# Two weighted graph layers closed in one block with node sums by tile, and the last dense tile of four attention layers turned and mixed between late items

## The edit

In the weighted layers `blend_and_norm` replaces the row of blocks and `node_sum`. One block holds the work of VectorE, ScalarE and TensorE. The blend is one scalar_tensor_tensor for each tile, and TensorE adds each tile to the node sum as it comes. Centring goes by groups of five tiles, ScalarE squares each group, and TensorE adds the squares by tile. The subtraction of the blend stands ahead of VectorE's wait for the exponential, and a root of one column stands ahead of the squares on ScalarE.

In the attention layers the flips, copies and mixes of the last dense tile stand inside the loop over the remaining quads: one quarter of the tile ahead of each of the four items. The item that was added up behind them is added up ahead of them. The counts of flips and mixes run by turns instead of by tiles, and the wait for the dense sums stands where it did, behind the loop.

```diff
@@ -1903,19 +1903,72 @@
             pool_did.did(G.memset(run_max[:, :, :], UNSET))
             pool_did.need(pool, pool_did.n)
 
-        def node_sum(src):
-
+        def blend_and_norm(sums, We, skip, gate, gate2, gamma, beta):
+            exp_at, squared_at, rooted_at = scalar_did.n + 1, scalar_did.n + 2, scalar_did.n + 3 + GROUPS
+            summed_at, squares_at = tensor_did.n + 1, tensor_did.n + 2
+            group = lambda t3, g: t3[:, g * GROUP:(g + 1) * GROUP, :]
+            gate_known, blended, centred = [], [], []
+            mean, rstd = col[:, 2, :], col[:, 3, :]
             with nc.Block(no_gpsimd_drain=True) as block:
+                @block.vector
+                def _(dve):
+                    vec_op(V.tensor_scalar(qe[:, :, :], sums[:, :, :, C], 1e-30, None, ALU.max))
+                    vec_op(V.reciprocal(qe[:, :, :], qe[:, :, :]))
+                    vec_op(V.tensor_tensor(heads_of(tb[:, :, :]), spread(We.rearrange("p (h c) -> p h c", h=HEADS), 1, T),
+                                           spread(sums[:, :, :, C + 1], 3, C), ALU.mult))
+                    vec_op(V.tensor_tensor(heads_of(tb[:, :, :]), heads_of(tb[:, :, :]), sums[:, :, :, 0:C], ALU.add))
+                    vec_op(V.tensor_tensor(heads_of(ta[:, :, :]), heads_of(tb[:, :, :]), spread(qe[:, :, :], 3, C), ALU.mult))
+                    vec_op(V.tensor_tensor(tb[:, :, :], ta[:, :, :], spread(col[:, 0, :], 1, T), ALU.mult))
+                    vec_op(V.tensor_reduce(gate, tb[:, :, :], X, ALU.add))
+                    vec_op(V.tensor_tensor(gate, gate, gate2, ALU.add))
+                    gate_known.append(vector_did.n)
+                    vec_op(V.tensor_tensor(tb[:, :, :], skip, ta[:, :, :], ALU.subtract))
+                    scalar_did.need(dve, exp_at)
+                    vec_op(V.tensor_scalar(gate, gate, 1.0, None, ALU.add))
+                    vec_op(V.reciprocal(gate, gate))
+                    for t in range(T):
+                        blended.append(vector_did.did(V.scalar_tensor_tensor(
+                            out=tb[:, t, :], in0=tb[:, t, :], scalar=gate[:, t:t + 1], in1=ta[:, t, :],
+                            op0=ALU.mult, op1=ALU.add)))
+                    tensor_did.need(dve, summed_at)
+                    vec_op(V.tensor_scalar(mean, ps[:, 0, 0:D], 1.0 / N, None, ALU.mult))
+                    for g in range(GROUPS):
+                        centred.append(vector_did.did(V.tensor_tensor(group(ta, g), group(tb, g), spread(mean, 1, GROUP),
+                                                                      ALU.subtract)))
+                    scalar_did.need(dve, rooted_at)
+                    vec_op(V.reciprocal(rstd, rstd))
+                    vec_op(V.tensor_tensor(rstd, rstd, gamma, ALU.mult))
+                    vec_op(V.tensor_tensor(ta[:, :, :], ta[:, :, :], spread(rstd, 1, T), ALU.mult))
+                    vec_op(V.tensor_tensor(ta[:, :, :], ta[:, :, :], spread(beta, 1, T), ALU.add))
+                    vec_op(V.scalar_tensor_tensor(out=h_all[:, :, :], in0=ta[:, :, :], scalar=0.0, in1=h_all[:, :, :],
+                                                  op0=ALU.max, op1=ALU.add))
+
+                @block.scalar
+                def _(act):
+                    vector_did.need(act, gate_known[0])
+                    scalar_did.did(A.activation(gate, gate, ACT.Exp, scale=-1.0))
+                    scalar_did.did(A.activation(rstd[:, 0:1], eps_ln[:, 0:1], ACT.Sqrt))
+                    for g in range(GROUPS):
+                        vector_did.need(act, centred[g])
+                        scalar_did.did(A.activation(group(tb, g), group(ta, g), ACT.Square))
+                    tensor_did.need(act, squares_at)
+                    scalar_did.need(act, scalar_did.n)
+                    scalar_did.did(A.activation(rstd, ps[:, 1, 0:D], ACT.Sqrt, bias=eps_ln[:, 0:1], scale=1.0 / N))
+
                 @block.tensor
                 def _(pe):
-
-                    nc.tensor.matmul(ps[:, 0, 0:D], valid[:, :], src[:, T - 1, :], start=True, stop=False)
-                    with pe.Fori(0, GROUPS - 1) as q:
-                        for k in range(GROUP):
-                            nc.tensor.matmul(ps[:, 0, 0:D], onesf[:, :], flat(src)[:, bass.ds(q * (GROUP * D) + k * D, D)],
-                                             start=False, stop=False)
-                    for t in range(T - GROUP, T - 1):
-                        mm = nc.tensor.matmul(ps[:, 0, 0:D], onesf[:, :], src[:, t, :], start=False, stop=(t == T - 2))
+                    def add_tiles(bank, t):
+                        return nc.tensor.matmul(ps[:, bank, 0:D], (valid if t == T - 1 else onesf)[:, :], tb[:, t, :],
+                                                start=(t == 0), stop=(t == T - 1))
+
+                    for t in range(T):
+                        vector_did.need(pe, blended[t])
+                        mm = add_tiles(0, t)
+                    tensor_did.did(mm)
+                    for t in range(T):
+                        if t % GROUP == 0:
+                            scalar_did.need(pe, squared_at + t // GROUP + 1)
+                        mm = add_tiles(1, t)
                     tensor_did.did(mm)
 
 
@@ -1978,45 +2031,7 @@
                         lambda: V.tensor_tensor(col[:, 1, :], wb[:, D:2 * D], wb[:, 2 * D:3 * D], ALU.subtract),
                         lambda: V.tensor_tensor(tb[:, :, :], skip, spread(col[:, 1, :], 1, T), ALU.mult),
                         lambda: V.tensor_reduce(gate2, tb[:, :, :], X, ALU.add)))
-            vector_block(
-                lambda: V.tensor_scalar(qe[:, :, :], sums[:, :, :, C], 1e-30, None, ALU.max),
-                lambda: V.reciprocal(qe[:, :, :], qe[:, :, :]),
-
-                lambda: V.tensor_tensor(heads_of(tb[:, :, :]), spread(We.rearrange("p (h c) -> p h c", h=HEADS), 1, T),
-                                        spread(sums[:, :, :, C + 1], 3, C), ALU.mult),
-                lambda: V.tensor_tensor(heads_of(tb[:, :, :]), heads_of(tb[:, :, :]), sums[:, :, :, 0:C], ALU.add),
-                lambda: V.tensor_tensor(heads_of(ta[:, :, :]), heads_of(tb[:, :, :]), spread(qe[:, :, :], 3, C), ALU.mult),
-                lambda: V.tensor_tensor(tb[:, :, :], ta[:, :, :], spread(col[:, 0, :], 1, T), ALU.mult),
-                lambda: V.tensor_reduce(gate, tb[:, :, :], X, ALU.add),
-                lambda: V.tensor_tensor(gate, gate, gate2, ALU.add))
-            with nc.Block(no_gpsimd_drain=True) as block:
-                @block.scalar
-                def _(act):
-                    scalar_did.did(A.activation(gate, gate, ACT.Exp, scale=-1.0))
-            vector_block(
-                lambda: V.tensor_scalar(gate, gate, 1.0, None, ALU.add),
-                lambda: V.reciprocal(gate, gate),
-                lambda: V.tensor_tensor(tb[:, :, :], skip, ta[:, :, :], ALU.subtract),
-                lambda: V.tensor_tensor(tb[:, :, :], tb[:, :, :], spread(gate, 2, D), ALU.mult),
-                lambda: V.tensor_tensor(tb[:, :, :], tb[:, :, :], ta[:, :, :], ALU.add))
-
-            node_sum(tb[:, :, :])
-            vector_block(
-                lambda: V.tensor_scalar(col[:, 2, :], ps[:, 0, 0:D], 1.0 / N, None, ALU.mult),
-                lambda: V.tensor_tensor(ta[:, :, :], tb[:, :, :], spread(col[:, 2, :], 1, T), ALU.subtract),
-                lambda: V.tensor_tensor(tb[:, :, :], ta[:, :, :], ta[:, :, :], ALU.mult))
-            node_sum(tb[:, :, :])
-            with nc.Block(no_gpsimd_drain=True) as block:
-                @block.scalar
-                def _(act):
-                    scalar_did.did(A.activation(col[:, 3, :], ps[:, 0, 0:D], ACT.Sqrt, bias=eps_ln[:, 0:1], scale=1.0 / N))
-            vector_block(
-                lambda: V.reciprocal(col[:, 3, :], col[:, 3, :]),
-                lambda: V.tensor_tensor(col[:, 3, :], col[:, 3, :], v_gate[:, l, 3 * D:4 * D], ALU.mult),
-                lambda: V.tensor_tensor(ta[:, :, :], ta[:, :, :], spread(col[:, 3, :], 1, T), ALU.mult),
-                lambda: V.tensor_tensor(ta[:, :, :], ta[:, :, :], spread(v_gate[:, l, 4 * D:5 * D], 1, T), ALU.add),
-                lambda: V.scalar_tensor_tensor(out=h_all[:, :, :], in0=ta[:, :, :], scalar=0.0, in1=h_all[:, :, :],
-                                               op0=ALU.max, op1=ALU.add))
+            blend_and_norm(sums, We, skip, gate, gate2, v_gate[:, l, 3 * D:4 * D], v_gate[:, l, 4 * D:5 * D])
         add_to_x(h_all[:, :, :])
 
 
@@ -2453,17 +2468,20 @@
                     base = i + first_tile
                     return base if isinstance(base, int) else engine.snap(base)
 
+                def counted_turn(engine, before, i):
+                    return i if l == 0 else engine.snap(before + i)
+
                 @block.vector
                 def _(dve):
                     n, before = before_of(dve)
 
                     def add_bias(i, parity, c):
-                        tile = counted(dve, i)
```

(32 more changed lines are left out.)

## The computation

```python
# third network: two weighted layers (4 heads of 32), after h = relu(x @ W_in + b_in)
for l in range(2):
    h_res = h
    q, k, v, e = ...                                  # projections of h, and of the edge weight
    alpha = einsum(q[tgt], k[src] + e) / sqrt(C)
    a = segment_softmax(alpha, tgt)
    out = segment_sum((v[src] + e) * a, tgt)
    x_r = h @ Wskip + bskip
    beta = sigmoid(concatenate([out, x_r, out - x_r]) @ Wbeta)
    h = beta * x_r + (1 - beta) * out
    mu, var = h.mean(axis=0), h.var(axis=0)           # over all nodes
    h = relu(gamma * (h - mu) * rsqrt(var + 1e-5) + beta_bn) + h_res

# fourth network: four attention layers of one head, after h = h @ Wn + bn
for l in range(4):
    Q, K, V = h @ WQ[l] + bQ[l], h @ WK[l] + bK[l], h @ WV[l] + bV[l]
    attn = segment_softmax(sum(Q[dst] * K[src]) / sqrt(128), dst)
    h = layernorm(h + segment_sum(attn * V[src], dst) @ WO[l] + bO[l], ln_g[l], ln_b[l])
return h @ Wout + bout
```

## The kernel as it stood

| | |
|---|---|
| time, median of 3 runs | 4764.74 us (4756.6 to 4770.27) |
| the profiled execution's own time | 4767.92 us |
| its span | 4766.1 us |
| busy: PE, DVE, ACT, POOL | 42%, 69%, 32%, 60% |
| mean granted TensorE clock | 0.776 |
| end of the first weighted layer (gate to residual sum) | 2674.6 to 2745.8 us of the span |
| the first attention layer's last gathers | to 3755.5 us of the span |

### Its profile

One profiled execution on the slowest core, in us unless ns is written; L12 is line 12 of the kernel. 1 busy time (PEld: TensorE's weight loads), 2 busy tenths in 40 slices (PEclk: granted clock), 3 DMA queues, 4 the chain that ended last, 5 costly groups with the idle time before them and its releaser, 6 DMA issues. The chain is left out here.

```text
span 4766.1 us, 71661 instructions
## 1 busy us (share of the span) xinstructions
PE 1983.1 (42%) x10811; PEld 1628.5 (34%) x10811; DVE 3286.5 (69%) x11406; ACT 1509.1 (32%) x4563; POOL 2875.2 (60%) x2933
## 2 busy tenths in 40 slices
PE   1000000000025544244444344444278889788886
PEld 1000000000024434233333233333257667576675
DVE  6751788888868888766666666666656566565664
ACT  0210333333313333221111011111046556566564
POOL 1466666666237777337777257777147567476675
PEclk9999999999975555565555565555599999899997
DMA  1011334333124444223333133333146466465563
GB/s 40 15 15 28 50 46 46 46 47 46 21 48 95 92 93 94 58 75 105 105 105 105 38 98 105 104 104 105 30 146 187 114 179 180 115 186 143 154 185 83
DMA packets 459269, 432.58 MB, mean 91 GB/s; under 512 B 286355, under 2 KB 363948, under 8 KB 458579
## 3 DMA queue, kind: packets, MB, share of 16 engines
q0 software_dynamic: 117728, 289.15, 25.6%
q1 hardware_dynamic: 341366, 141.77, 12.2%
HBM read 377.67 MB, written 52.93 MB: 90 GB/s over the span
## 5 line engine op out<-in xcount | busy, mean ns | idle before, releaser
L1667 POOL DMA_INDIRECT rows<-table,sources x1344 | 1305.5, 971 | 623.4 <-issue 394.1
L1715 PE MATMUL ps<-pv,ident 128*128 128x136 f32 (+1 forms) x2688 | 717.5, 447 | 1010.2 <-DVE pv L1818 1009.6
L1715 PEld LDWEIGHTS ps<-pv,ident 128*128 128x128 f32 x2688 | 612.4, 326 | 1110.6 <-DVE pv L1818 1110.6
L2596 POOL DMA_INDIRECT rows<-table,sources x768 | 735.4, 958 | 270.0 <-issue 241.7
L1065 POOL DMA_INDIRECT stage<-table,slot x520 | 522.2, 1004 | 277.3 <-issue 152.0
L897 PE MATMUL ps<-ident,htile 128*128 128x128 f32 x125 | 25.2, 349 | 1280.1 <-ACT htile L872 1275.1
L1680 ACT ACTIVATE pv<-dif 128x16 f32<-128x16 f32 x336 | 77.9, 232 | 1399.6 <-DVE dif L1806 1399.3
L897 PEld LDWEIGHTS ps<-ident,htile 128*128 128x128 f32 x125 | 19.2, 181 | 1286.6 <-ACT htile L872 1276.3
L1784 DVE TENSOR_TENSOR prod<-rows,stage 128x512 f32<-128x512 f32 x224 | 155.1, 692 | 340.1 <-issue 250.8
L2614 PE MATMUL ps<-stage,query_now 128*128 128x400 f32 x768 | 303.6, 523 | 77.1 <-ACT query_now L2708 77.1
L2497 DVE TENSOR_TENSOR prod<-rows,stage 128x512 f32<-128x512 f32 x192 | 136.5, 711 | 175.0 <-issue 145.3
(11 more groups left out here) (506 smaller groups left out, 5944.2 us busy)
## 6 DMA issues: line engine op xcount, KB each, us to landing
x_all<-edge_bias SPq DMA_DIRECT2D x192, 400.0 KB
rows<-table,sources POOLq DMA_INDIRECT x2112, 2.8
edge_bias<-stage SPq DMA_DIRECT2D x28, 800.0 KB
table<-stage SPq DMA_DIRECT2D x150, 128.0 KB
sources<-source_ranks SPq DMA_DIRECT2D x528, 2.0 KB
stage<-table,slot POOLq DMA_INDIRECT x520, 2.9
slot<-slots SPq DMA_DIRECT2D x336, 4.0 KB, 1.7
slot<-slots SPq DMA_DIRECT2D x192, 2.0 KB
```

What stands on the lines that cost most here:

```text
L1667: G.indirect_dma_start(out=rows[:, j, r, 0:table.shape[1]], out_offset=None, in_=table, in_offset=bass.IndirectOffsetOnAxis(ap=sources[:, ...
L1715: mm = nc.tensor.matmul(ps[:, j % 2, 0:W], ident[:, :], pv[:, j, r, 0:W], start=(r == 0), stop=(r == RANKS - 1))
L2596: G.indirect_dma_start(out=rows[:, j, r, 0:table.shape[1]], out_offset=None, in_=table, in_offset=bass.IndirectOffsetOnAxis(ap=sources[:, ...
```

## Measured

New time over old: 0.9905, so faster.

The changed kernel takes 4718.68 us (median of 4 runs, 4714.66 to 4722.56) against 4767.09 us before (4 runs), a ratio of 0.9905 with a 95% interval of 0.9893 to 0.9917. By the ratio that is about 45 us less; the two medians lie 48.4 us apart. 4715 us was forecast, in a range of 4698 to 4732.

A forecast was written before the change was run, and what follows sets the result against it. Weighted layers' ends were taken as bound by a serial chain, attention layers by GpSimd's gathers, with only the tail counting. Savings of 31 us and 19 us sum to 50 us, giving about 4715 us, range 4698 to 4732.

The forecast's parts named there:

- 16 us a layer: End of each weighted layer, a serial chain whose waits count in full: 16 us saved a layer, 31 us for two.
- a wait for each tile would slow TensorE: Weighted layers: per-tile waits may slow TensorE, so 31 us was taken for two layers at 16 us each.
- From the gate's last addition to the mean: Weighted layer, first node sum: TensorE trails the blend, 7.5 us saved; subtraction inside the exponential's wait, about 1 more.
- from the mean to the reciprocal: Weighted layer, second node sum's chain: 18.4 us becomes 10.4 with grouped centring and squares and a loaded root table, 8 us saved.
- the sum of squares: Weighted layer, second node sum: 25 tiles at TensorE's present pace of 8.2 us a sum.
- the tail behind the last gather: Attention layers, paced by GpSimd's gathers: only this tail counts; interleaving saves 4 to 5 us a layer, 19 us for four.
- four rounds of a quarter tile and an item: Attention tail: quarter tile (about 2.5 us), item's adding (1.1) and hand-overs every 4.3 us; four from 3745.4 end near 3762.
- The feared way to a slower kernel: Attention layers: hand-overs outweigh overlap, register arithmetic makes VectorE's turns pace three layers; about 4790 us; chance of slower 0.02.

## Looking back

### Why the forecast of the total held while one of its two parts did not

**The main cause of the gain.** The change made the kernel 0.95% faster (interval 0.83 to 1.07%). The cause is the weighted layers' new block, in which TensorE sums the nodes tile by tile beside the engines that make its input: with this part alone the kernel took 4721.53 us against 4761.31 us, 40 us less. In the profile the two stages fell from 70.68 and 70.35 us to 52.47 and 52.34 us, 36.2 us together.

**The weighted layers: the mechanism was right, the size a little low.** 16 us a layer was forecast and cut to 31 us for both, for fear that a wait for each tile would slow TensorE; 18.2 and 18.0 us were measured. The waits cost nothing that shows: TensorE's first sum took 7.2 us beside a blend of 6.65 us. Two terms were mis-sized, both too low. From the gate's last addition to the mean the stage lost 21.24 - 11.82 = 9.4 us where 7.5 and about 1 were forecast, and from the mean to the reciprocal 18.68 - 9.88 = 8.8 us where 8 were. Of the second, 0.7 us is the sum of squares, which was put at the old pace of 8.2 us and took 7.5 us; the granted clock was 0.78 in it, and 0.69 in the same sum before. What makes the gain was tested: with TensorE held until the last tile and the last group of squares, one block and all else kept, the stages took 62.95 and 62.48 us. So the overlap is worth 20.6 us of the 36.2. The other 15.6 us belong together to the subtraction beside the exponential, the squares on ScalarE, the earlier table load and the fewer block ends, and aren't split further. The table load that left the chain is 1.28 us long in the trace. The Trainium skill, ScalarE: Activation LUTs, What ACT_TABLE_LOAD costs, gives about 1283 ns for it and a drain of about 1380 ns beside it. The trace agrees on the load and shows no such drain here: after the change the load starts at 2686.59 us, 0.02 us after the exponential's end, and the next activation at 2687.88 us, 0.01 us after the load's end.

**The attention layers: the step that failed.** The forecast was 4 to 5 us a layer, 19 us in all, from the tail behind the last gather, by turning and mixing a quarter of the last dense tile ahead of each late item (the interleaving). With this part alone the kernel took 4758.1 us against 4761.31 us, ratio 0.9993 (0.9984 to 1.0002): nothing that can be told from none. The reading of the wait was right: VectorE stood 11.47 us for TensorE, which was busy with the last dense tile, and that wait is gone. The failing step was the silent assumption that the rows of the last items would be there once VectorE got to them. In the old trace VectorE came to the last three items of each layer only after their rows had landed, so no wait there showed them late. The DMA view of that trace did: 54.2% for 768 packets in 25 us, 282 ns a packet, where the four items ahead have 147 ns. In the changed kernel VectorE's product of the last item's rows starts 6.9 to 7.5 us after the last gather's issue in three layers and 11.4 us in the fourth. The sum of the first pack of tiles, with which a layer's finish gets under way, comes as late as before: the stretches from the last gather's issue to it add up to 80.7 us over four layers, 80.1 before. With the same attention code the kernel with this part alone has 73.7 us and the kernel whose TensorE waits for all tiles in the weighted layers has 79.2, so a gain of a few us can't be ruled out.

**What makes the rows late.** The gathered items come in quads of four; there are 46, so two items of the last quad are fillers, and their indices all name row 0. In the changed kernel's first layer the packets of that quad's gathers took 287 ns each where the quad ahead has 142 ns. With these indices spread over 128 rows they took 158 ns, and the stretches fell to 66.5 us, 44.5 us of it in the first three layers, where the kernels with the same attention order and the indices as they were have 49.9 to 55.5. The burst of four 400 KB loads in the middle of those gathers was the first suspect; held back alone it shortened the three first layers by no more than 0.6 to 1.2 us each, which is within the scatter. With both edits the stretches are 53.2 us; 7.8 of these last 13.3 us are the fourth layer, which the next paragraph explains, and 5.5 us the first three. Why repeated reads of one row are slow isn't shown.

**What spoiled the last layer.** GpSimd's addition of a bias to the nodes ran beside VectorE's product of the gathered rows, which took 8.01 us instead of 0.69. Interleaving had moved the product into that addition's window more fully (4.09 us before the change). With the load of the nodes held back until the last item's rows were used, the product took 0.69 us and the stretch fell from 25.2 to 16.2 us. The whole kernel took 4713.57 us against 4761.31 us, only 4 us less than the changed kernel by the ratios, which the intervals don't separate.

**The tail's size, given rows on time.** The forecast took four rounds of a quarter tile and an item at 4.3 us each from 3745.4 us, and 4 to 5 us a layer from them. Its own terms give less: the rounds end at 3762.6 us, 3.2 us ahead of the 3765.83 us of before, with the dense sums still behind. The rounds were sized well: with the fillers spread and the burst held, the last products of the first layer started 4.4 and 4.9 us apart. The clamp of the dense tiles' sums came 7.0 us after the last gather's issue there, where it had been 11.3 us before: 4.3 us, which is the 4 to 5 forecast, though not by its sum. The pair with and without the interleaving, both with rows on time, took 4713.33 and 4742.85 us. So the interleaving is worth 29.5 us where the rows are on time, and nothing that shows where they are not.

**Why the total came out all the same.** The parts measured alone gave 40 us (weighted) and 3 us (attention) by their medians, 43 us, which agrees with the 45 us of the whole change within the intervals; 31 and 19 us were forecast. So 9 us too little stood against 16 us too much, and that the total of 50 us came so close is luck. By the profiled stages alone the weighted part is worth 36.2 us; the profiled spans of the kernel before and the changed one also differ by 7.2 us ahead of all changed code. What of the few us between 36 and 45 is scatter, and what a small gain of the attention part (at most 8 us by its interval), stays open.

**The other side.** The feared way to a slower kernel, register arithmetic that slows VectorE's turns, did not come: from the first to the last gather the four layers took 240.7, 245.0, 244.0 and 241.0 us before and 241.4, 244.2, 242.4 and 240.2 us after.

### What to carry to other kernels

A wait that is seen to end on one engine may hide a second, later one: before counting the whole of it as gain, ask when every other input of the work behind it is ready, and read that from the landing of the DMA, not from the absence of a wait for it. Padding of gathers should not name one row: here the padding lay in the last quad, where the tail hung on it. Where a reduction follows an elementwise pass and both go tile by tile, letting the summing engine follow the producer within one block is worth about the shorter of the two passes: here VectorE's wait fell by 6.8 us beside a blend of 6.65 us, and by 3.7 us beside squares of 3.68 us.

### What the runs showed of the hardware

- Gathers with many indices on one and the same row of HBM were slow: 287 ns a packet against 158 ns with the fillers' indices spread, at nearly the same packets and bytes (768 of 2.10 MB, 762 of 2.07 MB). Which part of the memory path is slow isn't settled by these runs.
- GpSimd and VectorE: one tensor_tensor of 128x512 f32 with two SBUF inputs took 8.01 us beside seven of GpSimd's that took 8.22 us, and 0.69 us alone. It ended 0.3 us before the last of the seven, six of which took 1.27 us each and one 0.89 us. In the kernel with the fillers' indices spread it was a scalar_tensor_tensor of 128x4 that took 7.48 us instead of 0.17 beside them.
- A semaphore wait for each tile between VectorE and TensorE had no cost that shows: the 50 matmuls of the two sums took 7.2 and 7.5 us with the waits, and 7.8 and 8.2 us where TensorE waited once for all tiles. The granted clock goes with that difference: 0.78 in both sums with the waits, 0.74 and 0.72 without.
